# A silu of the convolution taken second instead of last, and the gate projection that waits for it

## What was changed

The silu of chunk 3 (line 720, source `psum` bank 6) moves from the end of the group's silus to directly behind that of chunk 0. The second gate projection, which writes bank 6, waits for two silus of its group, no longer for all four. The transposes still wait for all four.

```diff
@@ def gate(g, t):
                 pe.wait_ge(m_convx, CH * g + CH - 1 + t)
                 if t:
-                    pe.wait_ge(m_silu, CH * (g + 1))
+                    pe.wait_ge(m_silu, CH * g + 2)
                 token_major(psum[:, 7 - t % 2, :], t, 0, DI).then_inc(m_gate, 1)
@@ def convolved(g, b, between=False):
                     act.activation(hconv[b][:, c, :], cacc[:, c, :], ACT.Silu, bias=convb[:, c:c + 1]).then_inc(m_silu, 1)
                     if between and c < KD:
                         attention_weights_hi(act, 0, c)
-                act.wait_ge(m_pconv, g + 1)
-                act.activation(hconv[b][:, CV, :], psum[:, 6 if g else 1, MW:2 * MW], ACT.Silu, bias=convb[:, CV:CH]).then_inc(m_silu, 1)
+                    if c == 0:
+                        act.wait_ge(m_pconv, g + 1)
+                        act.activation(hconv[b][:, CV, :], psum[:, 6 if g else 1, MW:2 * MW], ACT.Silu, bias=convb[:, CV:CH]).then_inc(m_silu, 1)
```

## The computation

```python
proj = xn @ w_in
gate = proj[..., :D_INNER]                      # D_INNER = 512
ssm_in = proj[..., D_INNER:2 * D_INNER]
...
conv = conv_bias + sum((conv_weight[k] * xp[:, k:k + T, :] for k in range(D_CONV)))   # 4 taps
h = jax.nn.silu(conv)
...
y = jnp.einsum('bthpn,bthn->bthp', states, Ch).reshape(b, T, D_INNER)
y = y * jax.nn.silu(gate)
y = y @ w_out
```

## Where the time went without the edit

| what | value |
|---|---|
| median of 3 runs | 378.31 us (377.74 to 378.67) |
| the profiled execution's own time | 378.13 us |
| its span, slowest core (all cores) | 376.3 us (374.6 to 376.3) |
| PE, DVE, ACT, POOL busy | 89%, 75%, 60%, 45% |
| last chain: PE, DVE, ACT | 41%, 31%, 10% |
| last chain: DVE convolution steps (L938) | 5% |
| L938 DVE convolution steps | x36, mean 730 ns |

### Its profile

The page is one execution under the profiler, slowest core; times in us unless marked ns, Lnnn a source line. Parts: engine busy times, 40 slices in busy tenths (PEclk is TensorE's granted clock), DMA queues, the critical chain, the costliest instruction groups (busy, mean ns, idle before and its releaser), DMA issues.

```text
span 376.3 us, 6648 instructions; the slowest of 8 cores (374.6 to 376.3 us)
## 1 busy us (share of the span) xinstructions
PE 333.1 (89%) x2372; PEld 272.7 (72%) x2372; DVE 281.3 (75%) x815; ACT 226.9 (60%) x505; POOL 169.9 (45%) x159
## 2 busy tenths in 40 slices
PE   7797878899899999999997898997999997989981
PEld 4485756678777867877875797985787786679871
DVE  3664877998976977889878467866797797646673
ACT  0584766778462257788875573255888886463330
POOL 1303544644563967297782030143747867002120
PEclk9987899999999999999998999998999999899995
DMA  7900005000600000000005300060000000000001
GB/s 158 354 11 0 1 19 206 0 3 0 237 0 3 1 2 0 2 2 1 2 24 177 132 14 2 6 229 2 0 3 3 1 2 23 1 2 14 2 13 57
DMA packets 4902, 16.02 MB, mean 43 GB/s; under 512 B 646, under 2 KB 2054, under 8 KB 4358
## 3 DMA queue, kind: packets, MB, share of 16 engines
q1 hardware_dynamic: 4870, 15.60, 12.3%
HBM read 14.29 MB, written 0.66 MB: 40 GB/s over the span
## 4 chain that ended last, share of the span: by engine, by line
PE 41%; DVE 31%; ACT 10%; issue 8%; POOL 7%; DMA 2%; POOLq 0%; SPq 0%; DVEq 0%; ACTq 0%
PE psum L399 7%; PE psum L401 6%; PE psum L400 6%; DVE Pm L1634 5%; DVE cacc L938 5%; PE psum L1447 4%; POOL rnk L1737 3%; PE psum L1416 2%; PE psum L583 2%; POOL rk L1741 2%; DMA stage<-w_in 2%; PE psum L1429 2%; DVE gg L1972 2%; ACT ggT_hi L1943 2%; PE psum L1423 2%
## 5 line engine op out<-in xcount | busy, mean ns | idle before, releaser
L1525 ACT ACTIVATE Pm<-Pm,nb,s8q 128x256 f32<-128x256 f32 x80 | 47.1, 591 | 13.8 <-DVE nb L1639 13.7
L399 PE MATMUL psum<-hnT_hi,w_hi 128*128 128x384 f32 (+3 forms) x88 | 28.4, 322 | 5.2 <-DVE hnT_lo L1854 5.2
L1943 ACT ACTIVATE ggT_hi<-gg 128x384 fp32r<-128x384 f32 (+3 forms) x24 | 11.3, 471 | 30.5 <-DVE gg L1972 30.5
L938 DVE SCALAR_TENSOR_TENSOR cacc<-convx,msm,cacc 128x256 f32<-128x256 f32 x36 | 26.2, 730 | 4.0 <-ACT cacc L685 3.1
L1634 DVE CUSTOM_DVE_ANT_0 Pm<-psum,mask_sets 128x256 f32<-128x256 f32 x80 | 29.1, 419 | 0.0
L399 PE MATMUL psum<-wqkv_hi,hT_hi 128*128 128x512 f32 x64 | 27.6, 432 | 1.0 <-DVE hT_lo L1318 0.9
L1725 POOL TENSOR_TENSOR t<-t 128x512 f32<-128x512 f32 x10 | 13.0, 1296 | 33.5 <-DVE t L1354 33.5
L400 PE MATMUL psum<-hnT_lo,w_hi 128*128 128x384 f32 (+3 forms) x88 | 27.2, 309 | 0.0
L401 PE MATMUL psum<-hnT_hi,w_lo 128*128 128x384 f32 (+3 forms) x88 | 27.1, 308 | 0.0
L401 PE MATMUL psum<-wqkv_hi,hT_lo 128*128 128x512 f32 x64 | 25.7, 401 | 0.0
L400 PE MATMUL psum<-wqkv_lo,hT_hi 128*128 128x512 f32 x64 | 25.7, 401 | 0.0
(11 more groups left out here) (252 smaller groups left out, 1134.1 us busy)
## 6 DMA issues: line engine op xcount, KB each, us to landing
stage<-wqkv SPq DMA_DIRECT2D x2, 1536.0 KB, 8.3
stage<-w SPq DMA_DIRECT2D x2, 1386.0 KB, 8.3
tab<-rot SPq DMA_DIRECT2D x2, 768.0 KB, 10.7
stage<-w SPq DMA_DIRECT2D x2, 768.0 KB, 9.8
stage<-w_in SPq DMA_DIRECT2D x2, 612.0 KB, 7.7
xin<-x_in SPq DMA_DIRECT2D x4, 256.0 KB, 9.0
stage<-wo SPq DMA_DIRECT2D x2, 512.0 KB, 9.2
stage<-w_out SPq DMA_DIRECT2D x1, 512.0 KB, 9.0
```

The source lines that it names most:

```text
L399: pe.matmul(dst, hi_w, hi_x, start=start, stop=False, skip_group_check=True)
L938: ve.scalar_tensor_tensor(acc, convx[:, c, k:k + MW], convw[:, k, c:c + 1], acc, ALU.mult, ALU.add).then_inc(m_conv, 1)
L1525: last = act.activation(Pm[:, at, :, :], Pm[:, at, :, :], ACT.Exp, bias=nb[:, head:head + 1], scale=s8q[:, head:head + 1], accum_out=rs[:, ...
L1943: act.activation(ggT_hi[0:w, c, 0:tokens(b)], gg[c % 2][0:w, 0:tokens(b)], ACT.Copy).then_inc(f_gghi, 1)
```

## Expected

VectorE's own queue was taken to set what counts of TensorE's 4.2 us wait. Gains of 1.1 + 0.3 + 0 = 1.4 us off 378.31 us gave 376.9 us, 8 times in 10 between 375.3 and 378.4 us.

## Measured

Slower: a run takes 0.76% more time than it did.

The changed kernel takes 381.97 us (median of 7 runs, 381.12 to 383.2) against 378.67 us (7 runs) for the kernel before: ratio 1.0076, 95% interval 1.0053 to 1.0099. It is slower by about 3 us; 376.9 us was forecast.

The account below looks back on a forecast made before the run.

Parts of the forecast that it names:

- That TensorE stands still for the fourth silu: Slot after each group's convolution: TensorE waits for bank 6, 4.2 us over three groups; the second projection fills most of it.
- That 1.1 us is kept of the first group and 0.3 us of the second: VectorE waits 1.09 us and 0.18 us for normalised transposes after the gates; earlier gates save about 1.1 and 0.3 us.
- That nothing is gained in the third group: Third group: VectorE goes from tail statistics straight into xdt and yi without idling; TensorE needs that yi, so gain 0.
- The sum 1.1 + 0.3 + 0: Gains of the three groups in order, together 1.4 us, taken off the median of 378.31 us.
- The rival that was named for a slower end: GpSimd's earlier multiplications hit VectorE's convolution steps; two more collisions cost 2.6 us, about 379.6 us; chance of slower 0.11.

## Looking back

### Why the prediction was wrong

The main cause: in the third group the early second gate projection left TensorE standing still in one place, behind the decay sums, and its granted clock fell to the 1.2 GHz level. On six of eight cores the stage from that group's third silu to the filler matmuls ahead of the attention took 34.6 to 37.7 us instead of 31.5 us. The number that shows it: two kernels that differ in nothing but this one wait in this one group took 376.86 us (third group waits for four silus) and 381.97 us (for two), 5.1 us apart, with no core and six cores in the low clock. With the full change kept and three filler matmuls (1.51 us) put into that hole no core's clock fell there, and the kernel took 377.57 us.

- That TensorE stands still for the fourth silu, 1.4 us a group on average, and that the early projection fills it: right where it was read. The wait of 4.2 us in all is gone. But no step asked what TensorE waits for next, and 2.9 us of it came up there: 1.5 us more for `xdt`, 0.9 for the gate silus, 0.5 for `xnT_lo`.
- That 1.1 us is kept of the first group and 0.3 us of the second: right in size on the core that sets the time. From the first group's third silu to the second's it took 24.88 us instead of 25.95, and from there to the third's 27.54 instead of 27.83: 1.07 and 0.29 us. The mechanism holds only in part. With the silus in the new order and the early wait in the third group alone, the same two stages took 25.57 and 27.53 us: the order of the silus gave 0.38 us of the first and the whole of the second, which the prediction had put down to the earlier gates. That the second came out right was luck.
- That nothing is gained in the third group, since VectorE goes from its statistics straight into `xdt` and `yi` without idling: right as to the gain. With the third wait put back, and equally with the full change and the hole filled, this stage takes 31.48 us as before. VectorE does idle on that way, 0.81 us for GpSimd's `r_rstd`, before and after; the gate projections don't end that wait either. And TensorE's next step there needs `xdt` ahead of `yi`.
- The step that failed is the conclusion from it, that a third group that gains nothing also costs nothing. The sum 1.1 + 0.3 + 0 has a term that is missing: when TensorE comes early to a point that VectorE doesn't open any sooner, the idle time isn't removed, it moves. Before, it stood still for 1.0 us between the projections and 0.5 us ahead of the products with `xdt`, which wait for `yi`; after, for 1.5 us and 0.5 us with little more than a microsecond of work between, and then ran at half clock for up to almost 14 us. The term measures 6.2 us on the slowest core, 3.1 to 6.2 us on the six that have it.
- The rival that was named for a slower end, GpSimd falling on more of VectorE's convolution steps, was put at 379.6 us (378.31 - 1.4 + 2.6 is 379.5) and is not the cause. The steps' mean rose from 730 to 751 ns, 0.8 us over 36 of them, but it doesn't go with the time: the early wait in the third group alone took 382.05 us with a mean of 731 ns, and the full change with the hole filled 377.57 us with one of 750 ns.

That the loss was 3.3 us in the medians and not 6.2 - 1.4 = 4.8 us has two parts in the traces of the slowest cores, which end 3.0 us apart (376.3 and 379.3 us). Behind the fillers ahead of the attention the kernel before takes 242.4 us and the changed one 240.0: before, the core has three short low stretches there, at 201, 259 and 320 us, after, one, at 207 us, besides one at the end in both. Against that, the changed kernel's first group's third silu begins 0.63 us later. So the loss came out smaller than the missing term less the gains; whether the fewer low stretches later on follow from the change is not shown.

With the third wait put back the kernel is 2.1 us faster than the one before. The stages account for 1.4 us of that; the other 0.7 us were not isolated.

### What to carry to other kernels

When a wait is taken away ahead of an engine, ask for each place where it acts what the engine will wait for next. Where another engine's own queue opens that next step, the idle time only moves; on TensorE it may then join another hole, and what it costs is read from the granted clock by stage and core, not from the sum of idle time. A change that acts in several groups can be left out where it costs (here without the third group's early wait: 376.86 us), or the moved hole can be given filler matmuls (377.57 us). A change of two parts is best measured part by part: here the new order of the silus alone gave all that the second group gained. A kernel with the early wait in the first group alone was not run.

### What the runs showed of the hardware that was not expected

Equal idle time, unequal clock. On the slowest core of each run, from 98 to 112 us: with the third group waiting for four silus again PE waited 0.9, 0.4 and 0.5 us, and no core's clock fell; with the early wait in the third group alone it waited 1.3 and 0.5 us, the same 1.8 us in all, and six of eight cores fell. So the sum of idle time doesn't tell what the clock will do; how much of it must stand together was not measured.

The same instructions and the same waits don't decide it for every core: in the changed kernel cores 4 and 7 both waited 1.5 us and then 0.5 us; core 4 ran at 0.50 from 107 to almost 121 us and ended at 378.6 us, core 7 stayed at 1.00 and ended at 370.1 us. Of these 8.5 us this stage accounts for 6.2 (37.62 and 31.46 us); core 4 also has two more low stretches later, core 7 none before its end. The Trainium skill, "TensorE: Matmul & The Clock Gate", section "What's actually happening", says that the observation behind the gate runs freely and isn't reset when a kernel starts, so that the moment of a change differs between executions. The runs agree that it differs: core 7 had a mean clock of 0.979 in this execution and of 0.953 in another, where it ended at 378.9 us. That this is also what spared two cores of the eight is not shown.

The gain also depends on the clock. On cores whose clock was low at 42 to 46 us, the first group won almost nothing: on core 4 after, the third silus of groups 1 and 2 begin at 47.20 and 73.06 us, 25.86 us apart; on core 3 before, at 47.16 and 73.09, 25.93 us apart. There PE's convolution chunk took 3.5 us (core 3 before) instead of 2.0 (core 2 before) and the first projection came late against the silus (0.49 us ahead of the third, 46.67 to 47.16, where on core 2 it was 1.95 us ahead), so that the second followed it without a wait in the kernel before as well.
